# Two expert tiles measured inside the last attention chunk, block experts loaded ahead on TensorE, and the negated means on ScalarE

**Trace summary.** The page is one execution under the profiler, slowest core; times in us unless marked ns, Lnnn a source line. Parts: engine busy times, 40 slices in busy tenths (PEclk is TensorE's granted clock), DMA queues, the critical chain, the costliest instruction groups (busy, mean ns, idle before and its releaser), DMA issues.

```text
span 350.0 us, 8167 instructions
## 1 busy us (share of the span) xinstructions
PE 299.8 (86%) x1824; PEld 229.7 (66%) x1824; DVE 272.0 (78%) x939; ACT 246.3 (70%) x537; POOL 235.4 (67%) x370
## 2 busy tenths in 40 slices
PE   4866979898989989889788999999999998999930
PEld 4333546465546646555466999899999988888820
DVE  5598899999999999799775377998666656666650
ACT  2678699988888998889756667666766766666400
POOL 7982236669878787888478867878877554454470
PEclk9989699999999999999898999999999999999975
DMA  7232386425449984464485879877777788785000
GB/s 203 90 113 75 105 251 159 120 92 173 132 142 206 263 215 166 80 130 150 135 272 176 251 252 297 268 223 224 228 222 217 206 225 232 217 226 172 31 16 0
DMA packets 49429, 60.86 MB, mean 174 GB/s; under 512 B 5557, under 2 KB 38095, under 8 KB 49379
## 3 DMA queue, kind: packets, MB, share of 16 engines
q1 hardware_dynamic: 42806, 43.11, 47.0%
q0 software_dynamic: 6368, 16.82, 13.4%
q10 hardware_dynamic: 208, 0.41, 0.3%
HBM read 39.90 MB, written 20.87 MB: 174 GB/s over the span
## 4 chain that ended last, share of the span: by engine, by line
PE 55%; DVE 16%; issue 13%; ACT 7%; SPq 2%; DMA 2%; DVEq 1%; ACTq 1%; POOL 1%; POOLq 0%
PE bank L806 15%; PE bank L779 11%; PE bank L783 5%; DVE shared L1165 3%; PE bank L732 3%; PE bank L711 3%; PE bank L723 3%; PE bank L708 2%; PE bank L684 2%; PE bank L661 2%; PE bank L749 2%; PE bank L703 2%; ACT shared L897 2%; PE bank L792 2%; DVE xbn L1062 1%
## 5 line engine op out<-in xcount | busy, mean ns | idle before, releaser
L591 POOL DMA_INDIRECT out_dram<-shared,ids x71 | 71.8, 1012 | 45.9 <-DVE shared L1627 28.9
L516 POOL DMA_INDIRECT expert_rows<-rows,slots x64 | 64.8, 1013 | 18.9 <-issue 14.4
L806 PE MATMUL bank<-w_all,shared 128*128 x568 | 72.5, 279 | 2.6 <-issue 1.0
L806 PEld LDWEIGHTS bank<-w_all,shared 128*128 128x128 f32 x568 | 66.9, 192 | 6.3 <-issue 6.2
L974 ACT ACTIVATE shared<-bank,par 128x256 f32<-128x256 f32 x100 | 40.9, 470 | 22.3 <-PE bank L779 22.2
L779 PE MATMUL bank<-shared,early 128*128 128x256 f32 x200 | 49.3, 391 | 2.3 <-ACT shared L1006 2.3
L479 POOL TENSOR_SCALAR zz<-rows,negm,rstd 128x128 f32<-128x128 f32 x64 | 30.9, 491 | 25.1 <-ACT rstd L956 19.8
L779 PEld LDWEIGHTS bank<-shared,early 128*128 128x128 f32 x200 | 36.9, 195 | 7.1 <-ACT shared L1006 2.9
L1439 DVE TENSOR_TENSOR shared<-bank,b_bc 128x256 f32<-128x256 f32 (+1 forms) x46 | 15.8, 362 | 29.1 <-PE bank L806 18.4
L471 POOL TENSOR_SCALAR xh<-x_in,negm,rstd 128x128 f32<-128x128 f32 x64 | 30.6, 488 | 11.2 <-DVE shared L1138 10.8
L1006 ACT ACTIVATE shared<-bank,par 128x256 f32<-128x256 f32 (+1 forms) x46 | 22.6, 514 | 8.2 <-issue 5.1
(11 more groups left out here) (209 smaller groups left out, 673.3 us busy)
## 6 DMA issues: line engine op xcount, KB each, us to landing
early<-in_L_ffn_W_dram SPq DMA_DIRECT2D x25, 256.0 KB, 3.7
x_in<-expert_rows SPq DMA_DIRECT2D x15, 385.0 KB, 4.1
rows<-in_L_ffn_W_dram SPq DMA_DIRECT2D x21, 256.0 KB, 3.2
x_in<-in_L_attn_x_dram SPq DMA_DIRECT2D x16, 256.0 KB, 3.5
rows<-gates_rows SPq DMA_DIRECT2D x32, 128.0 KB, 4.9
full<-expert_rows SPq DMA_DIRECT2D x10, 385.0 KB, 4.7
expert_rows<-pad_rows SPq DMA_DIRECT2D x9, 385.0 KB, 9.1
full<-expert_rows SPq DMA_DIRECT2D x11, 192.5 KB, 3.1
```

The source lines that it names most:

```text
L516: pool.indirect_dma_start(rows_dram, bass.IndirectOffsetOnAxis(ap=slots[:, c * CN + t:c * CN + t + 1], axis=0), rows[:, c % RR, t, :], Non ...
L591: pool.indirect_dma_start(out_rows, bass.IndirectOffsetOnAxis(ap=ids[:, u % IR, t:t + 1], axis=0), u_sb[:, k, t, :], None, bounds_check=T - 1,
L806: mm = pe.matmul((ps_q, ps_k)[k][:, t * D:(t + 1) * D], hid[:, k, f, t * P:(t + 1) * P], of_expert(w2_all, e, f * D, (f + 1) * D), start=( ...
```

**Starting point.**

| what | value |
|---|---|
| median of 3 runs | 351.2 us (351.09 to 355.27) |
| profiled execution | 351.7 us, span 350.0 us |
| mean granted TensorE clock | 0.958 |
| TensorE busy | 299.8 us, 86% |
| VectorE busy | 272.0 us, 78% |
| ScalarE busy | 246.3 us, 70% |
| GpSimd busy | 235.4 us, 67% |

**Task.**

```python
x = L0_attn_x                                            # (32, 256, 128)
mod = (_silu(L0_c) @ L0_wmod).reshape(L0_c.shape[0], 6, 1, -1)
sa, ca, ga, sb, cb, gb = (mod[:, 0], mod[:, 1], mod[:, 2], mod[:, 3], mod[:, 4], mod[:, 5])
ga = (2 * (ga >= 0) - 1) * jnp.maximum(jnp.abs(ga), 0.25)
gb = (2 * (gb >= 0) - 1) * jnp.maximum(jnp.abs(gb), 0.25)
h = _layernorm(x, axis=-1) * (1 + ca) + sa
x = x + ga * attn(h)
h = _layernorm(x, axis=-1) * (1 + cb) + sb
x = x + gb * ffn(h)

# attn: sums along the 256 tokens of a sequence
K = jnp.exp(_linear(x, Wk1, bk1))
K_cum = jnp.cumsum(K, axis=1) + 1e-06
S = jnp.cumsum(K * V, axis=1) / K_cum                    # V = x
Q = jax.nn.sigmoid(_linear(x, Wq1, bq1))
O_ar = S * Q
E = jnp.concatenate([zero, V[:, 1:, :] - O_ar[:, :-1, :]], axis=1)
K2 = _ma_k_activation(_linear(qk2_in, Wk2, bk2))         # sigmoid; input moved by one token
S2 = jnp.cumsum(K2 * E, axis=1)
O_ma = S2 * Q2                                           # Q2 from Q, moved by one token
return _linear(O_ar + O_ma, Wproj, bproj)

# ffn: each token goes to one of 8 experts
assign = jnp.argmax(x @ centroids.T, axis=-1)
xn = (disp - mu) * jax.lax.rsqrt(var + LN_EPS) * ln_g + ln_b
h = jax.nn.relu(xn @ W1 + b1)                            # 128 -> 512
y = disp + h @ W2 + b2                                   # 512 -> 128
```

**Change tried.**

- In the opening, the load of `bproj` counts on `s_params` and not on `s_small`. ScalarE copies the biases after its first turned x tile. VectorE measures x chunk 3 before its first scan, chunk 4 where chunk 3 was, and chunk 5 where 4 and 5 were.
- The negation of the means goes from VectorE to ScalarE, from chunk 4 of x on and for all z.
- Tiles 0 and 1 are measured inside VectorE's last chunk, and tile 0 is normalised there. Their reciprocal deviations, turns and scalings stand earlier on ScalarE and TensorE.
- TensorE loads the experts of the 21 blocks into registers two at a time, beginning at tile 14.
- `plan_blocks` is no longer called for the steps before 7.

```diff
@@ SyncE
-            sp.dma_start(bproj_bc[:, :], bproj.partition_broadcast(B)).then_inc(s_small, 16)
+            sp.dma_start(bproj_bc[:, :], bproj.partition_broadcast(B)).then_inc(s_params, 16)
@@ GpSimd, shift_split
-                pool.wait_ge(s_small, 16 * 4)
+                pool.wait_ge(s_params, 16)
@@ TensorE
-                    pe.wait_ge(s_params, 48)
+                    pe.wait_ge(s_params, 64)
...
                     if o >= NF:
-                        e = expert_of(pe, o, t)
+                        e = of_blocks[entry(o, t) - NF]
...
+            of_blocks = []
             pe.wait_ge(s_experts, 16 * FC)
             pe.wait_ge(s_planned, 1)
+            turn_tile(0)
             logits(NC - 3)
             turn_back(NC - 3)
-            turn_tile(0)
+            turn_tile(1)
             for j in range(0, NJ + 1):
                 if in_b(j):
                     hidden(j)
-                if in_b(j + 1):
+                if in_b(j + 1) and j > 0:
                     turn_tile(j + 1)
...
-                    if j - 1 == NF:
-                        pe.wait_ge(s_planned, 4)
                     expert_out(j - 1)
+                if j == NF - NB // FS - 1:
+                    pe.wait_ge(s_planned, 4)
+                if NF - NB // FS - 1 <= j:
+                    for b in range(len(of_blocks), min(len(of_blocks) + 2, NB)):
+                        of_blocks.append(expert_of(pe, NF + b // FS, b % FS))
@@ ScalarE
-            act.wait_ge(s_small, 16 * 4)
-            act.copy(bias[:, 0:1], bias_raw[:, 0:1]).then_inc(s_bias, 1)
-            act.mul(bias[:, 1:2], bias_raw[:, 1:2], 0.5).then_inc(s_bias, 1)
-            act.mul(bias[:, 2:3], bias_raw[:, 2:3], 0.5 * MA_K * ISQ).then_inc(s_bias, 1)
-            act.wait_ge(s_bias, 3)
...
+            def minus_means(i, kinds):
+
+                if i == 4:
+                    act.wait_ge(s_negm, 4)
+                act.activation(negm[:, i, kinds, :], mv[:, i, kinds, :, 0], ACT.Copy, scale=-1.0).then_inc(s_negm, 1)
...
                 act.wait_ge(s_agz, CN * (y + 1))
+                minus_means(i, slice(1, 2))
...
                 if c == -2:
+                    act.wait_ge(s_small, 16 * 3)
+                    act.copy(bias[:, 0:1], bias_raw[:, 0:1]).then_inc(s_bias, 1)
...
+                if c == NC - 1:
+                    rstd_of_tile(0)
+                    rstd_of_tile(1)
...
                     act.activation(lnv[:, i, kinds, :], mv[:, i, kinds, :, 1], ACT.Ln, bias=epsv[:, :]
                                    ).then_inc(s_lnv, 1)
+                    minus_means(i, kinds)
...
             turned_z(NC - 3)
-            rstd_of_tile(0)
             rstd_of(NC - 2)
+            experts = [norm_of_expert(0)]
             sum_of(NC - 1)
-            experts = norm_of_expert(0)
-            rstd_of_tile(1)
+            experts.append(norm_of_expert(1))
             rows_of(NC - 3)
             rstd_of(NC - 1)
@@ VectorE
-                minus_means(a, True, False)
-
-            def minus_means(i, x, z):
...
+                if a < 4:
+                    dve.wait_ge(s_agx, CN * (a + 1))
+                    dve.tensor_scalar(negm[:, a, 0, :], mv[:, a, 0, :, 0], -1.0, None, ALU.mult).then_inc(s_negm, 1)
...
+            x_all(3)
             k_sum(0)
             kv(0)
             kv_sum(0)
-            x_all(3)
+            x_all(4)
             ratio(0)
...
             kv_sum(1)
-            x_all(4)
             x_all(5)
             for c in range(1, NC):
...
+                if c == NC - 1:
+                    tile_stats(0)
+                    tile_means(0)
...
                 if in_a(c):
                     gated_error(c)
+                if c == NC - 1:
+                    tile_stats(1)
+                    tile_means(1)
...
                 if in_a(c):
                     o_ma(c)
                 if c == NC - 1:
-                    dve.wait_ge(s_planned, 1)
-                    tile_stats(0)
-                    tile_means(0)
+                    dve.wait_ge(s_b2, 16)
+                    normalise_tile(0)
...
-                if c >= 0 and (in_a(a) or in_a(o)):
-                    minus_means(c + 5, in_a(a), in_a(o))
-
-            dve.wait_ge(s_b2, 16)
-            normalise_tile(0)
-            tile_stats(1)
-            tile_means(1)
+
+            normalise_tile(1)
             for t in range(CN):
                 z_stats(NC - 1, t)
-            normalise_tile(1)
             for t in range(CN):
                 z_means(NC - 1, t)
-            minus_means(NC + 5, False, True)
...
-                for part in range(5 * (j - 7), min(5 * (j - 6), 28) if j >= 7 else 0):
+                for part in range(5 * (j - 7), min(5 * (j - 6), 28)) if j >= 7 else ():
                     plan_blocks(part)
```

More of the change, by code:

```diff
@@ L921, in tanhs, with rstd_of_tile @@
                 act.activation(ps_q[:, :], ps_q[:, :], ACT.Tanh, bias=bias[:, 1:2], scale=0.5).then_inc(s_tq, 1)
+            def rstd_of_tile(v):
+                n = len(parts(v))
+                act.wait_ge(b_aggr, rows_so_far(v))
+                wait(act, b_rstd, v - 3)
+                act.activation(blnv[:, v % 4, 0:n], bmv[:, v % 4, 0:n, 1], ACT.Ln, bias=epsv[:, :]).then_inc(b_lnv, 1)
+                act.wait_ge(b_lnv, v + 1)
+                wait(act, b_z, FS * (v - 3))
+                act.activation(brstd[:, v % 4, 0:n], blnv[:, v % 4, 0:n], ACT.Exp, scale=-0.5).then_inc(b_rstd, 1)
             for c in range(-2, NC):
@@ L931, in _ @@
                 if c == -2:
+                    act.wait_ge(s_small, 16 * 3)
+                    act.copy(bias[:, 0:1], bias_raw[:, 0:1]).then_inc(s_bias, 1)
+                    act.mul(bias[:, 1:2], bias_raw[:, 1:2], 0.5).then_inc(s_bias, 1)
+                    act.mul(bias[:, 2:3], bias_raw[:, 2:3], 0.5 * MA_K * ISQ).then_inc(s_bias, 1)
+                    act.wait_ge(s_bias, 3)
                     act.wait_ge(s_gate, 1)
@@ L985, in relu_of_blocks @@
                     r.then_inc(b_hidA, 1)
[L987 to L994, removed]
             def norm_of_expert(n):
@@ L1023, in _ @@
                     rstd_of_tile(j + 2)
-                now = experts
+                now = experts[j]
                 wait(act, b_y, j - 1)
@@ L1031, in _ @@
                     relu_of_blocks(j, now, 1)
-                if in_b(j + 1):
-                    experts = norm_of_expert(j + 1)
+                if in_b(j + 1) and j > 0:
+                    experts.append(norm_of_expert(j + 1))
                 if j >= NF:
```

**Outcome.** The edit saved 1.5% of the run time.

The changed kernel takes 345.75 us (median of 5 runs, 344.8 to 348.23) beside 351.2 us for the kernel before (5 runs). The ratio is 0.985, 95% interval 0.9809 to 0.9892: faster by 1.5%. The forecast was 345.3 us. The profiled execution took 348.23 us with a span of 346.5 us, so this trace shows the slowest of the five.

The account below looks back on a forecast made before the run. The prediction took three stretches to set the end: opening, chunks (VectorE busy 29 of 30 us) and turn to the experts. With the blocks, 2.1 + 1.5 + 2.2 + 1.2 - 1.1 = 5.9 us gained, so 345.3 us, range 341.2 to 349.8.

Parts of the forecast that it names:

- Opening: Kernel start: first turned tile about 1.1 us earlier, x measurement moved to an idle stretch another 1.0 us; together 2.1 us gained.
- Negation: Chunks: negating the means costs busy VectorE about 0.13 us a chunk; moving it gives 1.5 us over some 12 chunks.
- Turn to the experts: Last chunk to expert tiles: dropped empty waits and earlier tiles 0 and 1 gain 2.2 us net, carried to the end.
- the empty waits: Before tile 2's means: VectorE idles 1.49 us passing empty waits of a range beginning below zero, which the change drops.
- the early tiles: Turn: tiles 0 and 1 measured and normalised earlier take ScalarE's second scaling out of TensorE's 1.52 us wait.
- the push of VectorE's chain in the last chunk: Last chunk: early measurements push VectorE's error chain by about 1.7 us, half of it slack.
- TensorE has no gap from there to 275 us: After the turn: TensorE has no gap until 275 us, so it carries the whole gain to the end.
- Blocks: Block steps: without loads between output products a step could fall from 4.65 to 4.45 us, about 1.2 us in six steps.
- the loads in the full tiles: Eleven full steps of 3.73 us without TensorE idle time: the 21 loads cost 0.1 us a step, 1.1 us.
- The way to the other side: Full tiles: if TensorE's instruction stream has no slack, two loads cost 0.8 us a step, 9 us in all; time 353.

**Why the prediction was right in its sum, and where its terms were off.**

The changed kernel took 345.75 and, on another chip, 346.47 us, 5.1 to 5.5 us less than the kernel before; the forecast was 5.9 us. The main cause is the mended range. VectorE no longer passes 180 waits that hold nothing, 40 of them ahead of the means of tile 2, where they left it idle for 1.49 us. With these waits put back alone, the kernel took 349.83 us, 3.4 us over the 346.4 us of all runs of the changed kernel. With them taken out of the kernel before and nothing else changed, it fell from 351.61 to 349.54 us on one chip. No other part moved the time by more than 1.2 us when it was undone. The size is less sure than the cause. The kernel with the waits back ran on a chip on which the changed kernel did not, beside three kernels that each lack another part and took 345.54 to 347.45 us. By the ratios to the kernel before the waits are worth 0.6 to 1.0 us in the changed kernel and 1.1 us in the kernel before.

**Opening, put at 2.1 us: right in mechanism, too high at the end.** The forecast said that the first tile no longer waits for bproj and that the second chunk's logarithm no longer waits for a measurement of x. Both are seen: VectorE's quotient of the second chunk starts at 27.6 us instead of 30.5, which is even more than was said. But with the old opening put back alone the time was 347.45 us, 1.1 us more, and that isn't proved different from nothing. The forecast carried the lead unchanged to the end. By the fourth chunk the lead over that kernel is 1.3 to 1.8 us in the two traces of the changed kernel, and at the last chunk 1.2 and 0.1 us. What takes it back is open. TensorE stands idle for 5.2 us before its product at 18.97 us and then works through 20 to 30 us at a granted clock of 0.61 to 0.64, against 0.86 with the old opening put back; but the kernel before with only its range mended, which has the old opening, shows 0.54 there, and the changed kernel with the negation back on VectorE, which has the new one, 0.88. The Trainium skill, TensorE: Matmul & The Clock Gate, Part 1, says that TensorE's clock is gated to half rate or full rate by how busy it has been recently. By that rule, the trace agrees: two matmuls that take 1.02 us at 45.07 us, at a granted clock of 1.00, took 2.07 us after the idle time. They took 2.07 us in the kernel before as well, after 3.11 us of idle time.

**Negation, put at 1.5 us: about right, not sharply measured.** With it back on VectorE alone the time was 347.52 us, 1.2 us more, with overlapping intervals. VectorE's waits for TensorE's logits are 4.0 to 4.7 us in the six traces with the negation on ScalarE and 2.3 to 2.9 us in the three others, so part of what it saves becomes a wait.

**Turn to the experts, put at 2.2 us: of its two reasons the empty waits held and the early tiles didn't.** From VectorE's last quotient to the first product of the second expert tile the kernel took 19.19 us before and 17.23 and 16.99 after, 2.0 to 2.2 us less. That this meets the forecast is partly luck: with the old opening or the register loads put back, which leaves the turn as it is, the same interval was 18.55 and 19.08 us, in traces with a granted clock of 0.74 and 0.66 from 175 to 185 us. The forecast gave the credit to the empty waits and to measuring, normalising and scaling two tiles early. With the two tiles late again and everything else kept, the interval was 17.85 us, and the time was 345.54 us, no more than with them early. The forecast rightly counted the push of VectorE's chain in the last chunk against the early tiles, and TensorE waits up to 1.62 us there. The waits came out dearer by the times than their idle 1.49 us. In the trace of the kernel with the waits put back TensorE stands idle for 2.33 and 1.17 us while it waits for VectorE and ScalarE, and then runs a stretch full of its own work, 185 to 195 us, at a granted clock of 0.53 instead of 1.00; its first output product comes 25.85 us after the last quotient. In the eight other traces that is 20.7 to 23.0 us. That TensorE has no gap from there to 275 us was nearly so: the kernel before has one of 0.38 us.

**Blocks, put at 1.2 us gained less 1.1 us for the loads in the full tiles: both terms missed, and they cancelled.** The loads in the full tiles cost nothing: the step stays at 3.73 us, and 16 steps from the ninth output product take 60.65 us against 60.69 before. In the blocks the output product did fall from 2.3 to 2.45 us to 1.95, but the next hidden product (the first of an expert's two) grew from about 2.0 to as much as 2.4 us, and part of it waits for VectorE's ReLU. The six steps that should fall from 4.65 to 4.45 us fell to 4.58. From the first block's hidden product to TensorE's end it is 51.46 us against 51.53. With the loads back at their use alone the time was 346.80 us, 0.4 us more, within the scatter of single runs, and the six steps again took 4.58 us.

**The way to the other side** was that the full tiles had no slack for two more loads each and would pay 0.8 us a step. The forecast's own rows give less, 0.43 us for the two loads between the products of two blocks (2.38 against 1.95 us). The steps of 3.73 us with and without the loads refute both.

So the total of 5.9 us came out close to the measured 5.1 to 5.5 in part by luck: an opening valued too high and waits valued too low balanced, and the two terms of the blocks cancelled. The parts undone one by one add to 3.4 + 1.1 + 1.2 + 0.4 - 0.9 = 5.2 us. They needn't add, as the 2.1 us of the mended range on the kernel before show, and all five differences are taken across chips. Left open is how much the waits cost beyond the idle time that they make, and how much of that is the clock: that would need the changed kernel on the same chip and traces of several executions.

**What to carry to other kernels.**

Idle time that a trace puts down to "issue" in front of an instruction, on an engine that isn't the bottleneck, is worth a look into the instruction stream: here it was a loop over an empty part of a plan that still issued its waits. A gain or a loss early in a chain should be looked at together with the idle time and the granted clock of TensorE behind it, and in more than one trace: here the clock at the same place differed between traces of kernels with the same code there, and two traces alone would have given it the wrong cause. Work taken out of the busy engine's stream, as the register loads in the blocks, gives only what the engine next in the loop leaves. And a part should be put back on the same chip as the whole change, or its price holds the difference of the chips.

**What the runs showed of the hardware that was not expected.**

- An instruction wait that is already satisfied isn't free: 40 of them left VectorE idle for 1.49 us in the kernel before and 1.83 us where they were put back, 37 to 46 ns each, and the 35 of the next step for 1.13 and 1.12 us, 32 ns each. The Trainium skill, Advanced Engine Details and Errata, Network/Comms, gives 50 to 100 ns for a sequencer's reading of a semaphore value; the waits measured here cost a little less than that, and the measurement decides.
- The same instructions on the same data took 138.1 to 140.7 us from the second to the last chunk. In that span the stretches at the lower clock lay at different places from trace to trace, for instance 0.83 or 1.00 from 40 to 50 us in two executions of the changed kernel.
- TensorE's instructions came 0.80 and 0.42 us late in one execution of the changed kernel, with nothing in the trace that they waited for, and not in the other; in the kernel before one came 0.38 us late.
- Two register loads a step disappeared entirely behind 3.73 us of matmuls, but the same loads between the 16 output products of two blocks stretched most of these from 1.95 to between 2.1 and 2.45 us.
